# Two-layer block: where the quantising of the weights runs, beside the projections or beside attention

## What was changed

`KD`, the number of calls that run beside the projections, goes from 24 to 16 (`NT` is 16). These are the sixteen of x; all 68 calls of the weights run beside attention, where 60 of them ran.

```diff
 CALLS = [("xn", i, 0, DM) for i in range(NT)] + WPIECES
 NQ = len(CALLS)
-QH, KD = NQ, 24
+QH, KD = NQ, NT
```

## What the kernel has to compute

```python
x = x + scan_layer(layernorm(x)) + tensor_train_ffn(layernorm(x))      # layer 0
xn = layernorm(x)                                                      # layer 1
x = x + attention(xn, w_qkv, w_o) + fp4_ffn(xn, w_gate, w_up, w_down)

def attention(xn, w_qkv, w_o):
    q, k, v = split(xn @ w_qkv)            # 16 heads of 64
    q, k = rotate(q), rotate(k)
    return softmax(causal(q @ k.T / 8)) @ v @ w_o

def fp4_quant_dequant(x):                  # blocks of 16 along the last dim
    scale = max(max(abs(xb)) / 6.0, 1e-12)
    return GRID[searchsorted(MID, abs(xb / scale))] * sign(xb) * scale

def fp4_ffn(x, w_gate, w_up, w_down):      # I = 2816
    q = fp4_quant_dequant
    h = silu(q(x) @ q(w_gate).T) * (q(x) @ q(w_up).T)
    return q(h) @ q(w_down).T
```

## Where the time went without the edit

| | |
|---|---|
| time, median of 3 (lowest to highest) | 2002.2 us (2001.0 to 2002.8) |
| profiled execution, its own time | 1998.6 us |
| its span, slowest core | 1997.0 us |
| projections, first q and k matmul to the fence | 780 to about 1015 us |
| attention, to the first gate matmul | about 1015 to 1460 us |
| VectorE, one call of 1024 columns beside the projections: L1021, L1023, L1026, L1049, L1053 | 1.21 + 0.31 + 0.55 + 1.17 + 1.23 = 4.48 us |
| VectorE, the same beside attention | 1.21 + 0.59 + 0.55 + 1.43 + 2.40 = 6.17 us |

### Its profile

How to read it: one execution, slowest core, us unless ns; L and a number is a source line. 1 busy time by engine, 2 the same in 40 slices (tenths; PEclk the granted TensorE clock), 3 DMA queues, 4 the chain that set the end, 5 groups by cost and what they waited for, 6 DMA issues and landing times.

```text
span 1997.0 us, 31243 instructions; the slowest of 8 cores (1975.8 to 1997.0 us)
## 1 busy us (share of the span) xinstructions
PE 1559.4 (78%) x9411; PEld 728.6 (36%) x9539; DVE 1548.1 (78%) x1374; ACT 1123.0 (56%) x1508; POOL 1100.9 (55%) x549
## 2 busy tenths in 40 slices
PE   4476676776766635777977878887799999989999
PEld 4343343343444312333422222222134444464444
DVE  6799999999888973888878889998848878871101
ACT  6588878758777643555567778999722232320000
POOL 0189989989777950443555556566615555550000
PEclk9688889879788976899978789999889999999999
DMA  6710010611110139787533333357663233256542
GB/s 168 195 43 22 22 43 22 106 54 53 43 43 22 32 105 190 170 203 192 138 101 96 99 108 112 103 136 174 139 135 79 77 80 85 59 113 182 132 132 90
DMA packets 252341, 204.60 MB, mean 102 GB/s; under 512 B 158417, under 2 KB 207026, under 8 KB 252146
## 3 DMA queue, kind: packets, MB, share of 16 engines
q1 hardware_dynamic: 230482, 193.74, 36.9%
q0 software_dynamic: 20928, 8.72, 3.8%
q10 hardware_dynamic: 768, 0.14, 0.0%
HBM read 111.60 MB, written 58.26 MB: 85 GB/s over the span
## 4 chain that ended last, share of the span: by engine, by line
PE 35%; DVE 20%; issue 13%; DVEq 9%; ACT 7%; DMA 7%; SPq 4%; POOLq 2%; ACTq 1%; POOL 1%
PE ps L1701 14%; DVE h_s L969 12%; PE ps L1815 8%; DVEq L1022 4%; ACT dA_s L835 3%; PE ps L1806 3%; POOLq L215 2%; DMA swp<-raw 2%; DVEq L1050 2%; PE ps L1476 2%; PE ps L1497 2%; DVE q_r L1053 1%; SPq L1433 1%; PE ps L1519 1%; PE ps L708 1%
## 5 line engine op out<-in xcount | busy, mean ns | idle before, releaser
L987 POOL TENSOR_TENSOR hc_s<-h_s,C_b 128x1024 bf16<-128x1024 f32 x256 | 550.0, 2150 | 163.5 <-DVE h_s L969 135.5
L1568 ACT ACTIVATE prob<-ps,shf_p 128x1024 bf16<-128x1024 f32 (+1 forms) x320 | 303.2, 995 | 52.8 <-PE ps L1480 33.9
L708 PE MATMUL ps<-diag,uT_s 128*128 128x128 bf16 x2048 | 181.1, 240 | 186.0 <-DVE h_s L969 182.4
L1034 POOL TENSOR_TENSOR q_v<-q_v,q_rs 128x1024 f32<-128x1024 f32 (+1 forms) x84 | 193.8, 2308 | 237.2 <-DVE q_rs L1026 237.2
L1072 POOL TENSOR_TENSOR q_w<-q_r,q_am 128x1024 bf16<-128x1024 f32 (+1 forms) x132 | 247.8, 1877 | 133.1 <-DVE q_r L1053 132.7
L835 ACT ACTIVATE dA_s<-delta_b,w_acol 128x1024 bf16<-128x1024 bf16 x256 | 289.7, 1139 | 48.1 <-DVE h_s L969 45.0
L969 DVE TENSOR_TENSOR_SCAN h_s<-dA_s,carry,ps 128x1024 f32<-128x1024 bf16 x128 | 290.0, 2326 | 25.2 <-ACT dA_s L835 17.7
L969 DVE TENSOR_TENSOR_SCAN h_s<-dA_s,ps 128x1024 f32<-128x1024 bf16 x128 | 280.7, 2265 | 8.2 <-PE ps L708 6.0
L708 PEld LDWEIGHTS ps<-diag,uT_s 128*128 128x128 bf16 x2048 | 142.4, 108 | 301.3 <-issue 297.7
L1476 PE MATMUL ps<-qT,kT 64*128 64x512 bf16 (+3 forms) x640 | 127.0, 389 | 83.6 <-ACT prob L1568 75.8
L1720 ACT ACTIVATE g_s<-ps 128x512 f32<-128x512 f32 (+1 forms) x96 | 53.8, 561 | 213.6 <-PE ps L1701 119.0
(11 more groups left out here) (165 smaller groups left out, 2438.7 us busy)
## 6 DMA issues: line engine op xcount, KB each, us to landing
q_v<-w_gate SPq DMA_DIRECT2D x22, 512.0 KB, 4.2
q_v<-w_up SPq DMA_DIRECT2D x22, 512.0 KB, 3.9
hq_scr<-q_w SPq DMA_DIRECT2D x40, 256.0 KB, 2.1
xa<-x SPq DMA_DIRECT2D x16, 512.0 KB, 10.6
C_b<-c_scr SPq DMA_DIRECT2D x32, 256.0 KB, 9.8
xp_s<-x SPq DMA_DIRECT2D x16, 512.0 KB, 4.3
x_scr<-xp_s SPq DMA_DIRECT2D x16, 512.0 KB, 3.2
q_v<-x_scr SPq DMA_DIRECT2D x16, 512.0 KB, 4.8
```

The lines of the kernel that those rows point to most:

```text
L708: mm = pe.matmul(P.ps[:, at:at + 128], slot(P.t["uT_s"], u % 2, HF)[:, j * 128:(j + 1) * 128], P.t[f"diag{u // 8}"][:, (n * 8 + j) * 128:( ...
L987: pool.tensor_tensor(slot(P.t["hc_s"], s % 5, HF), slot(P.t["h_s"], s % 3, HF), slot(P.t["C_b"], n, HF), Alu.mult).then_inc(P.sem("sc_hc"), 1)
L1034: pool.tensor_tensor(blocks(slot(P.t["q_v"], k % 3, 1024)[:, 0:w], w), blocks(src, w), rs, Alu.mult).then_inc(P.sem("q_v"), 1)
L1568: act.activation(both_heads(slot(P.t["prob"], V % 4, 1024), lo), both_heads(P.bank(2 * (V % 2), 2), lo), Act.Exp, bias=P.t["shf_p"][:, g:g ...
```

## Measured

The kernel now needs 2.0% more time.

The kernel became slower. Executions of the kernel after took 2039.1 and 2042.1 us where the kernel before took 1999.0 to 2002.8 us beside them: a ratio of 1.0197, with a 95% interval of 1.0172 to 1.0221, about 39 us. Two further executions, at 2127 and 2138 us, had the cores of one die at a lower clock and are left out of every comparison.

A forecast was written before the change was run, and what follows sets the result against it. The prediction took DVE to bound attention: 54 us more there, less 19 us saved in the projections (17 for q and k, 2 for v), made 35 us more, or 2037 us, with a range of 2019 to 2052 us.

The forecast's parts named there:

- Eight more steps so cost 54 us, all on the path.: Attention: eight added quantising steps, each 6.17 us of DVE work plus 0.6 us of gaps, lengthen the stage by 54 us.
- Attention is bound by DVE: Attention: DVE, busy 377.3 of 423 us, sets the pace, not TensorE or the exponentials.
- I take 17 us: Projection units of q and k: about 5.3 fewer steps save 17 us, below the 29 us if DVE alone paced.
- and 2 us more: Projection stage, the 16 units of v, which the PE paces: a further saving of 2 us.
- The stages behind attention don't change.: Stages after attention: no change in time.
- The strongest way to the other side: Attention paced by exponentials: new steps fill 46 us of idle DVE, cost 8 us; projections give 29 us; kernel 1981 us.

## Review

### Why the prediction came out near, and which of its steps failed

The prediction was 2037 us, 35 us more, for a measured 39 us. Its direction and its place, attention, were right; two of its terms were not. It charged attention 11 us too much and credited the projections with 16 us too much, and the two went against each other in the sum. That the total came out so near is luck.

**The main cause.** Eight quantising calls more beside attention lengthened that stage by 43.2 us, from 435.2 to 478.4 us. What sets its pace is a loop of VectorE and GpSimd that each call goes through: VectorE's addition (L1049), GpSimd's first product (L1034), VectorE's subtraction (L1053), GpSimd's second product (L1072) and VectorE's reciprocal (L1026), one after the other, 6.76 us a round. With an eighth of the columns left out of all 68 calls on all engines, about the work of the eight moved calls, the round fell to 6.06 us, attention by 35.3 us and the whole kernel to 1.0008 of the time before (0.9989 to 1.0028), though all 68 calls still ran there.

**"Eight more steps so cost 54 us, all on the path."** The price of a call was put at 6.17 us of VectorE's work and 0.6 us between its operations, which adds up to the length of a round, 6.76 us; but 43.2 of the 54 us arrived. Two things were wrong in it. The 0.6 us were read out of 46 us in which VectorE was idle, as if nearly all of it lay between its operations. On core 6 it was idle for 48.0 us in the whole stage; the gaps before three of its operations in each call (L1023, L1026 and L1053) come to some 18 us, 0.3 us a call, and some 29 us were waits: 13.6 us for the PE, 7.7 us for a load, 4.7 us for squares and 3.1 us at the start. And such waits can be filled: 8.1 of the 13.6 us for the PE were gone after the change. VectorE's busy time rose by 49.4 us there, its idle time fell by 9.6 us, and the stage on that core grew by the 39.8 us between them.

**"Attention is bound by DVE."** Half of it. An eighth less work on VectorE's three wide operations took 16.1 us off attention; an eighth less of one GpSimd product, with VectorE's work whole, took 12.6 us. GpSimd was idle for a third of the stage and yet in the loop, because its operations and those of VectorE with two operands in SBUF don't run side by side: L1053 took 2.28 to 2.73 us when it began beside a running product of GpSimd, and 1.22 to 1.23 us, with the same operands, when none ran. The 2.40 us that the prediction took for it in attention are the mean of both kinds. It counted them as work of VectorE alone.

By the Trainium skill's page "SBUF — State Buffer", section "Who interferes with whom", a VectorE instruction with two SBUF inputs contends with a GpSimd instruction that reads SBUF, and whichever comes later is blocked for the whole of the other. The trace agrees: where L1034 was running when L1053 began, L1053 took 2.72 us in the median and ended 1.08 to 1.09 us behind it, and with its squares in PSUM it took 1.23 us at most.

**"I take 17 us" for q and k, "and 2 us more" for v.** This was the largest miss. The projections gave 2.8 us, not 19. The units of q and k became 6.7 us longer with a third fewer calls. VectorE was busy for 35.2 of 40 us there, and that was taken for near the bound; when it fell to 29.7, its wait for the swapped halves of q and k, which come by DMA, grew from 26.9 to 52.6 us. The calls now came in every third unit. With the same sixteen calls in every second unit, q and k took 167.7 us for the 173.6, and that wait, over a slightly shorter stretch, was 29.8 us for 49.5. So the wide spacing with fewer calls was 5.9 us slower there than the narrow one with more; why, isn't shown. What the change gave was behind q and k: with the calls in every second unit the projections took 228.6 us, 8.3 less than before, of which 4.6 in the units of v and 3.4 at the fence behind them, where the last calls of weights no longer ran. Less 5.5 for the spacing, that is the 2.8 measured.

**"The stages behind attention don't change."** So it was: 540.3 and 540.8 us.

**The strongest way to the other side**, attention at the pace of the exponentials, had it that eight calls would fill idle time and cost 8 us. The runs rule it out: 35.3 us went with an eighth of the quantising while every exponential and matmul of attention stayed.

**The clock.** TensorE's granted clock over the whole stage on core 6 was 0.88 before and 0.83 after. It isn't what sets the length of the stage: with the work of ScalarE and GpSimd left out of eight calls attention was 15.8 us shorter at a clock of 0.81, and with the sixteen calls of x in every second unit it was as long as after the change (479.8 us) at 0.80.

### What to carry to other kernels

Price work that moves between stages by what it costs in the stage it goes to, and ask for each operation that costs more there what it waits for inside its own duration: a "busy" VectorE can be one that is blocked by GpSimd, and then both engines' times add up in the pace. When an experiment takes out a dose of work, spread it as evenly as the work is, and take it from all engines of the loop: VectorE's whole work of 8 single calls, 49 us, bought 17.7 us, as it then waited for squares and loads, and about the work of 8 calls, taken from all engines and spread over all 68, bought 35.3 us. And where small steps are woven into a loop with DMAs in it, their spacing is a parameter of its own: the units of q and k with calls in every third unit were 5.9 us slower than with calls in every second, though they held fewer of them.

### What the runs showed of the hardware

- VectorE's `scalar_tensor_tensor` on 128x1024 fp32 took 1.16 to 1.23 us with one operand in PSUM, whatever GpSimd did. With both in SBUF it took 1.22 to 1.23 us with no GpSimd product running; begun beside a running one it took 1.63 to 2.96 us on core 6, 2.72 in the median for the subtraction L1053, and ended 1.08 to 1.09 us behind that product.
- It holds the other way too: GpSimd's product of 128x1024 took 1.93 us free and 2.65 us when begun 0.29 us behind such an operation of VectorE.
- A small `tensor_scalar` (128x65 fp32, L1023) took 0.20 us when no GpSimd product was running; begun beside one it took 0.38 to 0.99 us and ended 0.05 us behind it. The Trainium skill, "SBUF — State Buffer", section "Who interferes with whom", counts `tensor_scalar` among the operations that can take the shared pair of ports, where its operands meet the conditions, and `tensor_reduce` on trn2 among those that never do. The trace agrees with both: the maxima (L1021, 128x1024) kept their 1.20 to 1.22 us beside a running product.
